# A decoder layer on eight cores: selected query stacks, a three-bank ring and row maxima split on GpSimd

## The chip, the cores and the metric

The kernel runs on one Trainium2 chip, on all eight cores at once. Each core takes one of the eight sequences of the batch, with its own copy of all weights, and no core talks to another. The metric is the device time of the slowest core in microseconds (us): the median of three runs of the kernel before is 164.41 us (164.2 to 164.41).

## The reference

One post-layernorm decoder layer on x (8, 512, 256) with a context of the same shape. It has three parts, each followed by a residual sum and a layernorm over the 256 features:

```python
x = layernorm(x + attn(x))          # 16 heads of 16, linear attention: (elu(q)+1), (elu(k)+1),
                                    # k and v through a latent of 64
x = layernorm(x + xattn(x, ctx))    # 16 heads of 16, softmax(q k^T / 4) v over 512 context tokens
x = layernorm(x + ffn(x))           # 4 experts, top 2: relu(Wi x + B_e A_e x) Wo, LoRA rank 4
```

The change lies almost wholly in the second part, where for each head `scores = q @ k.T / 4`, `attn = softmax(scores)`, `out = attn @ v`.

## The kernel before, in words

Every engine has its own program in one block, and semaphores written out by hand order them; the order of the instructions on each engine is the order in the source.

**Stacks.** Scores are wanted at float32 accuracy from bf16 products. The projected queries and keys are split in three bf16 parts each (high, middle, low), and six products of parts are summed by stacking them along the contraction: `QS` and `KS` hold, for each head, 6 x 16 = 96 partitions by 512 tokens. The projections leave the features of a head scattered over the partitions (the weights are permuted by `by_feature` so that feature d of the heads lies side by side), and DMAs on the SP queue copy each part to its places in the stacks: `stack_K` six DMAs of 256 KB, `stack_Q` six of 128 KB for each half of the features (heads with even slots are c = 0, odd ones c = 1).

**Two passes over the scores.** The 16 heads go in four groups (g) of four (j). The maximum pass works on tiles: tile n is one head and one block of 128 queries, `max_scores` multiplies stacks to 128 x 512 scores in PSUM, and VectorE's `row_max` reduces them to 128 negated maxima. There are 64 tiles. After each eight tiles (two heads, number k) the maxima are split in three bf16 parts by four small VectorE operations (`split_max`), transposed by TensorE (`max_rows`) and copied by ScalarE (`rows_copy`) into partitions 96 to 98 of `QS`; the same partitions of `KS` hold ones. The score pass works in 32 pairs p (two heads, one block of 128 keys): `scores` multiplies 99 rows, so that it yields scores minus maxima; ScalarE takes the exponential; `values` multiplies by V, which has 16 value columns and 16 columns of ones for the denominators. Two pairs make one value unit u; its eight matmuls (four heads, two halves of the queries) are issued one half in each pair, six pairs behind the scores.

**Order in the pairs.** TensorE leads with 12 maximum tiles, then each pair issues its scores, its tiles (three in the first four pairs, then two), half a value unit, and at fixed pairs the transposes of maxima (`max_rows`) and of finished outputs (`out_rows` after pairs 15, 26, 31; `att2_columns` after 28). Maximum tiles alternate between PSUM banks 4 and 5 (`MX`); everything that is transposed shares bank 7 (`MB`).

**The first heads.** The first six tiles don't use the stacks: ScalarE writes masked keys `kmask` (the key projection under `headmask`), and TensorE multiplies whole queries by them in float32. From tile 6 on the stacks are used, and TensorE waits for all `KS` DMAs and the six `QS` DMAs of c = 0.

**GpSimd** makes the constants first, adds a bias to x, takes the low part of the keys, splits the second half of the queries, then splits the LoRA weights (`loraB`, 16 partitions by 1024) in four operations, issues six DMAs of them, and splits five of eight 512-column pieces of the FFN weights. The other three are VectorE's, at pair 30.

## Time and profile before

The profiled execution is that of the slowest core, core 1: a span of 165.2 us from the first to the last instruction. The eight cores have spans from 160.5 to 165.2 us.

| stretch (us from the start) | what runs |
|---|---|
| 0 to 28 | loads, linear attention |
| 28 to 40 | first layernorm, stacks of keys start, query projection |
| 40 to 50 | six early tiles, then a wait |
| 50 to 57.3 | tiles 6 to 11 |
| 57.3 to 104.7 | pairs 0 to 23, with the remaining 52 tiles |
| 104.7 to 118.7 | pairs 24 to 31 and the last values |
| 118.7 to 165.2 | output projection, second layernorm, FFN, third layernorm |

| engine | busy us | share of the span |
|---|---|---|
| TensorE | 143.6 | 87% |
| VectorE | 110.3 | 67% |
| ScalarE | 72.1 | 44% |
| GpSimd | 62.4 | 38% |

Busy time of TensorE is modelled at the end of a pipelined matmul, so two matmuls issued 0.22 us apart show as 0.60 us together; the distance between starts is what one costs. "PEclk" is the share of TensorE's full clock of 2.4 GHz that was granted; 0.50 is 1.2 GHz. What stands in brackets at the end of a row is the idle time of that engine just before, and whose result ended it.

### The profile page before, as it was taken

The numbers are of one execution on the slowest core, as the hardware profiler recorded it, in microseconds if no ns is written. First come the engines' busy times: TensorE is split into PE (matmuls) and PEld (weight loads), VectorE is DVE, ScalarE is ACT, GpSimd is POOL, SyncE is SP. The second block draws the span as 40 slices with busy tenths as digits, with TensorE's granted clock in tenths as the row PEclk, the third lists the DMA queues.
The fourth block names the chain that finished last, engine by engine and source line by source line (L and its number), as shares of the span: only waits on it lengthen the run. The fifth ranks groups of instructions, "written<-read, shape, count | busy, mean of one in ns | idle before, by whom it ended". The sixth has DMA issues, their size and how long they took to land.

```text
span 165.2 us, 2363 instructions; the slowest of 8 cores (160.5 to 165.2 us)
## 1 busy us (share of the span) xinstructions
PE 143.6 (87%) x869; PEld 74.0 (45%) x869; DVE 110.3 (67%) x253; ACT 72.1 (44%) x100; POOL 62.4 (38%) x73
## 2 busy tenths in 40 slices
PE   6599899999907998997798999999997998999910
PEld 2134566863302433331323333333573995689910
DVE  2064757854826489979788979538457184999891
ACT  3017406533000269774466687976313503655011
POOL 6974300740170007039999300000004600499432
PEclk9999999999995699999779999999999999999997
DMA  5996000899980004979400000000000000000003
GB/s 120 197 309 218 0 0 4 124 121 116 117 95 0 0 0 88 123 138 326 146 18 6 0 0 4 0 0 0 4 2 0 4 0 0 0 0 4 0 0 127
DMA packets 7417, 9.96 MB, mean 60 GB/s; under 512 B 1085, under 2 KB 5181, under 8 KB 7406
## 3 DMA queue, kind: packets, MB, share of 16 engines
q1 hardware_dynamic: 6510, 8.76, 27.7%
q10 hardware_dynamic: 704, 0.86, 2.1%
q0 software_dynamic: 192, 0.20, 0.5%
q8 instruction: 7, 0.11, 0.3%
q14 instruction: 4, 0.03, 0.1%
HBM read 5.94 MB, written 0.52 MB: 39 GB/s over the span
## 4 chain that ended last, share of the span: by engine, by line
PE 63%; DVE 18%; DMA 8%; ACT 3%; SPq 2%; POOL 2%; issue 2%; POOLq 0%; ACTq 0%; DVEq 0%
PE ps L1124 10%; PE ps L1085 8%; PE ps L1112 7%; PE ps L1231 7%; PE ps L1253 6%; DVE nm L767 5%; DMA w_dq<-in_attn_Wdq 4%; DMA QS<-q_part 4%; PE ps L976 3%; PE ps L991 3%; PE ps L970 3%; PE ps L1095 3%; DVE stats L655 3%; SPq L353 2%; PE ps L1149 1%
## 5 line engine op out<-in xcount | busy, mean ns | idle before, releaser
L767 DVE TENSOR_REDUCE nm<-ps 128x1 f32<-128x512 f32 x64 | 42.9, 687 | 13.7 <-PE ps L1085 12.5
L591 ACT ACTIVATE prob<-ps 128x1024 f32<-128x1024 f32 x32 | 32.7, 1024 | 13.3 <-PE ps L1112 12.6
L1085 PE MATMUL ps<-KS,QS 96*128 96x512 bf16 x58 | 23.6, 417 | 6.8 <-DMA QS<-q_part 4.4
L1124 PE MATMUL ps<-prob,V 128*32 128x256 f32 x256 | 20.1, 402 | 0.3 <-DVE O L849 0.3
L1112 PE MATMUL ps<-QS,KS 99*128 99x512 bf16 x64 | 19.7, 389 | 0.0
L411 POOL TENSOR_TENSOR rstd<-vareps,half 128x2 f32<-128x2 f32 x6 | 4.5, 751 | 39.6 <-DVE vareps L661 39.6
L1085 PEld LDWEIGHTS ps<-KS,QS 96*128 96x128 bf16 x58 | 5.7, 100 | 24.8 <-DVE nm L767 14.7
L487 POOL TENSOR_TENSOR hid_part<-prob,hid_part 128x512 fp32r<-128x512 f32 x7 | 11.9, 1736 | 11.5 <-ACT hid_part L516 11.5
L516 ACT ACTIVATE QS<-ps 3x1024 bf16<-3x1024 bf16 x7 | 7.1, 1017 | 20.2 <-PE ps L1095 20.2
L991 PE MATMUL ps<-warm 128*128 128x512 bf16 x41 | 13.7, 460 | 1.3 <-DVE warm L648 1.3
L1253 PE MATMUL ps<-w_out_part,hid_part 128*128 128x256 f32 x96 | 12.5, 289 | 0.0
L1231 PE MATMUL ps<-x2T_part,w_i_part 128*128 128x256 f32 (+1 forms) x72 | 12.5, 327 | 0.0
L1253 PEld LDWEIGHTS ps<-w_out_part,hid_part 128*128 128x128 f32 x96 | 12.0, 189 | 0.3
L1124 PEld LDWEIGHTS ps<-prob,V 128*32 128x32 f32 x256 | 5.6, 109 | 12.3 <-issue 8.1
L1231 PEld LDWEIGHTS ps<-x2T_part,w_i_part 128*128 128x128 f32 x72 | 10.2, 190 | 1.2 <-issue 0.2
L944 DVE TENSOR_TENSOR prob<-prob,O 128x512 f32<-128x512 f32 x8 | 7.8, 974 | 0.3
L1112 PEld LDWEIGHTS ps<-QS,KS 99*128 99x128 bf16 x64 | 5.5, 99 | 5.0 <-issue 1.9
L512 ACT ACTIVATE x<-x,shift,rstd 128x256 f32<-128x256 f32 x4 | 2.4, 600 | 12.0 <-POOL shift L415 12.0
L991 PEld LDWEIGHTS ps<-warm 128*128 128x128 bf16 x41 | 4.4, 112 | 6.8 <-issue 3.5
L401 POOL MEMSET KS<- 3x8192 bf16 x1 | 6.9, 6919 | 0.1
L693 DVE TENSOR_SCALAR headbias<-headmask,cols 128x8 f32<-128x8 f32 x1 | 2.5, 2485 | 6.2 <-DMA cols<-in_cols 6.2
L1095 PE MATMUL ps<-identb,nm_part 128*3 128x128 bf16 x64 | 5.3, 230 | 1.5 <-DVE nm_part L789 1.3
(181 smaller groups left out, 227.3 us busy)
## 6 DMA issues: line engine op xcount, KB each, us to landing
KS<-k_part SPq DMA_DIRECT2D x6, 256.0 KB, 8.3
QS<-q_part SPq DMA_DIRECT2D x12, 128.0 KB, 5.4
w_i<-in_ffn_WiT SPq DMA_DIRECT2D x1, 1024.0 KB, 5.9
w_out<-in_ffn_WoT SPq DMA_DIRECT2D x1, 1024.0 KB, 8.9
xT<-in_xT SPq DMA_DIRECT2D x2, 256.0 KB, 5.3
...
```

The source lines that it names most:

```text
L487: nc.gpsimd.tensor_tensor(hid_part[1][:, f % HID, :], hid[:, f, :], hid_part[0][:, f % HID, :].bitcast(F32), ALU.subtract).then_inc(hid_lo, 1)
L516: return nc.scalar.activation(dst, src, ACT.Copy)
L591: nc.scalar.activation(prob[:, u % PROBS, 2 * i:2 * i + 2, :], ps[:, SC[p % 2]:SC[p % 2] + 2, :], ACT.Exp, scale=SCALE).then_inc(exp_done, 1)
L767: nc.vector.reduce_max(nm[:, g % 2, t, j:j + 1], ps[:, MX[n % 2], :], AX_X, negate=True)\
L944: nc.vector.tensor_tensor(hid[:, f, :], hid[:, f, :], t2[:, f % 2, :], ALU.add).then_inc(h_ready, 1)
L991: nc.tensor.matmul(ps[:, bank, :], warm[:, 0:P], warm[:, :], start=True, stop=True)
L1085: nc.tensor.matmul(ps[:, MX[n % 2], :], QS[0:ROWS, slot(g, j), chunk(t)], KS[0:ROWS, slot(g, j), :], start=True, stop=True).then_inc(mx_do ...
L1095: last = nc.tensor.transpose(ps[ROWS:MROWS, MB, :].bitcast(BF16)[:, a * T + t * P:a * T + (t + 1) * P], nm_part[:, g % 2, t, :, 2 * i + a] ...
L1112: last = nc.tensor.matmul(ps[:, SC[p % 2] + a, :], KS[0:MROWS, head, chunk(kt)], QS[0:MROWS, head, :], start=True, stop=True)
L1124: last = nc.tensor.matmul(ps[32 * j:32 * j + 32, OB, queries], V[:, kt, GH * g + j, :], prob[:, u % PROBS, j, queries], start=(kt == 0 and ...
L1231: nc.tensor.matmul(ps[:, f % Z, ts], w_i_part[w][:, c * F + f * P:c * F + (f + 1) * P], x2T_part[a][:, c, ts], start=(n == 0 and c == 0 an ...
L1253: last = nc.tensor.matmul(ps[:, Z + j // 2, (j % 2) * D:(j % 2 + 1) * D], hid_part[a][:, f % HID, chunk(j)], w_out_part[w][:, f * D:(f + 1 ...
```

## The change

- **First query stacks by selection.** Constant 0/1 matrices `pick` (three parts, four heads, 128 x 96) are made on GpSimd. Three accumulated matmuls for each of the first four heads (`pick_part`) gather a head's rows of the three query parts into 96 partitions of PSUM, and ScalarE copies them into `QS` (`pick_copy`). The heads of group 0 no longer come by DMA: of c = 0 only the upper half of the partitions does. The masked keys and their float32 tiles go; all 64 tiles use the stacks, and tile 0 waits for all of `KS`.
- **Permutation.** `by_feature` now groups the heads by fours, so that a group's features lie in one half of the partitions. Each stacking DMA is split in two of half the size: 12 for `KS`, 6 for `QS` with c = 0 and 12 with c = 1.
- **Second query projection.** It moves from pairs 0 and 1 into the lead, after tiles 1 and 3. One warming matmul stands after each tile from 5 to 11, where there were two after each from 8 to 11.
- **Three-bank ring.** Banks 4, 5 and 7 are handed out in turn to tiles, transposed maxima, transposed outputs and columns. The last transposes move from bank 7 to bank 0, and the output projection first waits for the normalised outputs of group 2.
- **Whole value units.** The first 12 value units are issued whole, four matmuls of 512 columns every second pair, not eight of 256 spread over two.
- **Maxima split on GpSimd.** The splits k = 1 to 6 move from VectorE to GpSimd, interleaved with its FFN weight pieces. k = 1 is transposed four tiles later than before.
- **LoRA weights over 128 lanes.** `loraB` is 128 x 128, loaded and split early, and its six DMAs move from GpSimd's queue to SP's. `w_o2`, `loraB` and `w_ga` are loaded before the stacks.

```diff
+RING = (MX[0], MX[1], MB)
...
-        loraB = sb("loraB", [ER, F])
-        loraB_part = [sb(f"loraB_part{i}", [ER, F], BF16) for i in range(NSPLIT)]
+        loraB = sb("loraB", [P, ER * F // P])
+        loraB_part = [sb(f"loraB_part{i}", [P, ER * F // P], BF16) for i in range(NSPLIT)]
...
+            pick = [sb_early(f"pick{i}", [P, GH, ROWS], BF16) for i in range(NSPLIT)]
...
-        LAST_BANK = (MB, SC[1] + 1)
+        LAST_BANK = (SC[0], SC[1] + 1)
+        PICK_BANK = (1, 2, 3, 0)
...
-        AT_ONCE = (0, 1, HALVES - 1)
+        AT_ONCE = (0, HALVES - 1)
...
+        def split_of(k):
+
+            return (nm_split, AT_ONCE.index(k) + 1) if k in AT_ONCE else (nm_pool, k)
+
+
+        RING_ORDER = []
+
+        def in_ring(first, last):
+            for n in range(first, min(last, TILES)):
+                RING_ORDER.append(("max", n))
+                if n in ROWS_AFTER_TILE:
+                    RING_ORDER.append(("rows", ROWS_AFTER_TILE[n]))
+
+        in_ring(0, MAX_LEAD)
+        for p in range(PAIRS):
+            in_ring(MAX_TILES[p][0], MAX_TILES[p][2])
+            if p in ROWS_AFTER_PAIR:
+                RING_ORDER.append(("rows", ROWS_AFTER_PAIR[p]))
+            if p in OUT_AFTER:
+                RING_ORDER.append(("out", OUT_AFTER.index(p)))
+            if p == COLUMNS_AFTER:
+                RING_ORDER.append(("columns", 0))
+        RING_BANK = {what: RING[at % len(RING)] for at, what in enumerate(RING_ORDER)}
...
+            load(loraB[:, :], d["ffn_BT"], loraB_in)
+            load(w_o2[:, :, :], by_chunk("xattn_WoT"), w_o2_in)
+            load(w_ga[:, :, :], by_chunk("ffn_WgA"), w_ga_in)
...
             def stack_K(part, signal):
                 sp.wait_ge(signal, C)
                 for t in range(NTERM):
-                    if K_PART[t] == part:
-                        sp.dma_start(KS[t * DH:(t + 1) * DH, :, :], k_part[part][:, :, :]).then_inc(KS_in, 16)
+                    for a in range(2):
+                        if K_PART[t] == part:
+                            sp.dma_start(KS[t * DH:(t + 1) * DH, a * HL:(a + 1) * HL, :],
+                                         k_part[part][a * P // 2:(a + 1) * P // 2, :, :]).then_inc(KS_in, 16)
 
             def stack_Q(c, part, signal, count):
                 sp.wait_ge(signal, count)
                 for t in range(NTERM):
-                    if Q_PART[t] == part:
-                        sp.dma_start(QS[t * DH:(t + 1) * DH, c:H:C, :], q_part[part][:, c, :]).then_inc(QS_in[c], 16)
+                    for a in range(1 - c, 2):
+                        if Q_PART[t] == part:
+                            sp.dma_start(QS[t * DH:(t + 1) * DH, a * HL + c:(a + 1) * HL:C, :],
+                                         q_part[part][a * P // 2:(a + 1) * P // 2, c, :]).then_inc(QS_in[c], 16)
...
+            sp.wait_ge(setup_pool, SETUP_LORA)
+            for t, w in enumerate(K_PART):
+                sp.dma_start(lora_k[t * DH:(t + 1) * DH, :], loraB_part[w][:, :]).then_inc(lora_in, 16)
+
+            sp.wait_ge(QS_in[1], 16 * 2 * NTERM)
+            sp.wait_ge(mx_free, NT * (GH - 1) + 1)
...
+            for i in range(NSPLIT):
+                step(nc.gpsimd.memset(pick[i][:, :, :], 0.0))
+            by_head = ident[:, 0:P // 2].rearrange("p (d j) -> p j d", j=GH)
+            for t, part in enumerate(Q_PART):
+                step(nc.gpsimd.tensor_copy(pick[part][:, :, t * DH:(t + 1) * DH], by_head))
...
+            pool.wait_ge(loraB_in, 16)
+            step(nc.gpsimd.tensor_copy(loraB_part[0][:, :], loraB[:, :]))
+            step(nc.gpsimd.tensor_tensor(loraB[:, :], loraB[:, :], loraB_part[0][:, :], ALU.subtract))
+            step(nc.gpsimd.tensor_copy(loraB_part[1][:, :], loraB[:, :]))
+            step(nc.gpsimd.tensor_tensor(loraB_part[2][:, :], loraB[:, :], loraB_part[1][:, :], ALU.subtract))
...
-                pool.dma_start(lora_k[t * DH:(t + 1) * DH, :], loraB_part[w][:, :]).then_inc(lora_in, 16)
-
+            def split_max(k):
+
+                g, i = k // 2, k % 2
+                js = slice(2 * i, 2 * i + 2)
+                whole = nm[:, g % 2, :, js]
+                high, middle, low = (nm_part[:, g % 2, :, a, js] for a in range(NSPLIT))
+                at = 3 * (k - 1)
+                if g >= 2:
+                    pool.wait_ge(rows_done, k - 3)
+                pool.wait_ge(mx_free, HT * (k + 1))
+                nc.gpsimd.tensor_copy(high, whole).then_inc(nm_pool_step, 1)
+                pool.wait_ge(nm_pool_step, at + 1)
+                nc.gpsimd.tensor_tensor(whole, whole, high, ALU.subtract).then_inc(nm_pool_step, 1)
+                pool.wait_ge(nm_pool_step, at + 2)
+                nc.gpsimd.tensor_copy(middle, whole).then_inc(nm_pool_step, 1)
+                pool.wait_ge(nm_pool_step, at + 3)
+                nc.gpsimd.tensor_tensor(low, whole, middle, ALU.subtract).then_inc(nm_pool, 1)
+
+            split_max(1)
+            split_max(2)
             for i, (raw, high, low, arrived) in enumerate(PIECES[:POOL_PIECES]):
+                if i in (0, 1, 3, 4):
+                    split_max((3, 4, None, 5, 6)[i])
...
-            act.wait_ge(bias_ready, 1)
-            for j in range(EARLY_HEADS):
-                nc.scalar.activation(kmask[:, j, :], ps[:, 0, :], ACT.Identity, bias=headbias[:, j:j + 1],
-                                     scale=headmask[:, j:j + 1]).then_inc(kmask_ready, 1)
...
-                nc.scalar.activation(q2[:, c, :], ps[:, bank, :], ACT.Identity, bias=b_q2[:, c:c + 1])\
-                    .then_inc(q2_ready, 1)
                 nc.scalar.activation(q_part[0][:, c, :], ps[:, bank, :], ACT.Identity, bias=b_q2[:, c:c + 1])\
                     .then_inc(qhi_ready, 1)
+
+            def pick_copy(j):
+                act.wait_ge(picked, j + 1)
+                copy(QS[0:ROWS, slot(0, j), :], ps[0:ROWS, PICK_BANK[j], :]).then_inc(pick_ready, 1)
...
+            for j in range(GH):
+                pick_copy(j)
+            Q_high(1, OB)
+            nc.scalar.activation(q2[:, 1, :], ps[:, OB, :], ACT.Identity, bias=b_q2[:, 1:2]).then_inc(q2_ready, 1)
...
-                    elif done >= 0 and done not in AT_ONCE and 1 <= since <= 4:
-                        split_max(done, since - 1)
...
+            def pick_part(j, part):
+
+                ins = nc.tensor.matmul(ps[0:ROWS, PICK_BANK[j], :], pick[part][:, j, :], q_part[part][:, 0, :],
+                                       start=(part == 0), stop=(part == NSPLIT - 1))
+                if part == NSPLIT - 1:
+                    ins.then_inc(picked, 1)
+
+
+            taken = []
+
+            def take(kind, at, released, count):
+
+                if len(taken) >= len(RING):
+                    pe.wait_ge(*taken[-len(RING)])
+                assert RING_ORDER[len(taken)] == (kind, at)
+                taken.append((released, count))
+                return RING_BANK[kind, at]
...
+                bank = take("max", n, mx_free, n + 1)
+                if n == 0:
+                    pe.wait_ge(KS_in, 16 * 2 * NTERM)
+                if g == 0 and t == 0:
+                    pe.wait_ge(pick_ready, j + 1)
+                if n == GH * NT:
                     pe.wait_ge(QS_in[0], 16 * NTERM)
                 if n == C * GH * NT:
-                    pe.wait_ge(QS_in[1], 16 * NTERM)
-                nc.tensor.matmul(ps[:, MX[n % 2], :], QS[0:ROWS, slot(g, j), chunk(t)], KS[0:ROWS, slot(g, j), :],
+                    pe.wait_ge(QS_in[1], 16 * 2 * NTERM)
+                nc.tensor.matmul(ps[:, bank, :], QS[0:ROWS, slot(g, j), chunk(t)], KS[0:ROWS, slot(g, j), :],
...
-            def values(u, halves=(0, 1)):
+            def values(u):
                 g, kt = u // KT, u % KT
                 if kt == 0 and g:
                     pe.wait_ge(o_copied, g)
                 pe.wait_ge(exp_done, KT * (2 * g + 1) + kt + 1)
-                for h in halves:
-                    queries = slice(h * T // 2, (h + 1) * T // 2)
-                    for j in range(GH):
-                        last = nc.tensor.matmul(ps[32 * j:32 * j + 32, OB, queries], V[:, kt, GH * g + j, :],
-                                                prob[:, u % PROBS, j, queries], start=(kt == 0 and h == 0),
-                                                stop=(kt == KT - 1), skip_group_check=True)
-                if halves[-1] == 1:
-                    last.then_inc(pv_done, 1)
+                for j in range(GH):
+                    last = nc.tensor.matmul(ps[32 * j:32 * j + 32, OB, :], V[:, kt, GH * g + j, :],
+                                            prob[:, u % PROBS, j, :], start=(kt == 0), stop=(kt == KT - 1),
+                                            skip_group_check=True)
+                last.then_inc(pv_done, 1)
...
-            keep_warm(SC[1], 4)
             pe.wait_ge(V_ready, 2)
             pe.wait_ge(kr_ready, 2)
-            pe.wait_ge(q2_ready, 1)
-            maxima(0, EARLY + 2)
-            for n in range(EARLY + 2, MAX_LEAD):
-                maxima(n, n + 1)
-                keep_warm(SC[1], 2)
             pe.wait_ge(setup_pool, SETUP_K)
-            pe.wait_ge(qr_ready, 1)
+            pe.wait_ge(qhi_ready, 1)
+            for j in range(GH - 1):
+                pick_part(j, 0)
+            pe.wait_ge(qmid_ready, 1)
+            for j in range(GH - 1):
+                pick_part(j, 1)
+            pe.wait_ge(qlo_ready, 1)
+            for j in range(GH - 1):
+                pick_part(j, 2)
+            maxima(0, 1)
+            for part in range(NSPLIT):
+                pick_part(GH - 1, part)
+            for n in range(MAX_LEAD):
+                if n:
+                    maxima(n, n + 1)
+                if n > GH:
+                    keep_warm(SC[1], 1)
+                if n in Q1_AFTER:
+                    project_half(OB, w_q2, x1T, chunk(1), Q1_AFTER.index(n), Q_done)
+            pe.wait_ge(pick_ready, GH)
             for p in range(PAIRS):
                 scores(p)
                 maxima(*MAX_TILES[p][0:2])
-                if p < C:
-                    project_half(OB, w_q2, x1T, chunk(1), p, Q_done)
-                if C < p < VALUES_LAG:
-                    pe.wait_ge(qhi_ready, C)
+                if p < VALUES_LAG:
+                    pe.wait_ge(q2_ready, 1)
                     keep_warm(OB, 2)
                 v = p - VALUES_LAG
                 if 0 <= v < 2 * (UNITS - KT):
-                    values(v // 2, (v % 2,))
+                    if v % 2 == 0:
+                        values(v // 2)
...
+            pe.wait_ge(att2_ready, NG - 1)
...
-    by_feature = lambda w: w.reshape(-1, HL, DH, *w.shape[1:]).swapaxes(1, 2).reshape(w.shape)
+    by_feature = lambda w: w.reshape(-1, 2, GH, DH, *w.shape[1:]).swapaxes(2, 3).reshape(w.shape)
...
-        "ffn_BT": a["ffn_B"].transpose(0, 2, 1).reshape(-1, a["ffn_B"].shape[1]),
+        "ffn_BT": a["ffn_B"].transpose(0, 2, 1).reshape(P, -1),
```

## Rows read from the trace of the kernel before

**Rows 1.** The page: chain that ended last by engine, and DMA share in 40 slices.
```profile
PE 63%; DVE 18%; DMA 8%; ACT 3%; SPq 2%; POOL 2%; issue 2%; POOLq 0%; ACTq 0%; DVEq 0%
DMA  5996000899980004979400000000000000000003
```
**Rows 2.** Windows: length; busy PE, PEld, DVE, ACT, POOL; PEclk; DMA share; GB/s.
```profile
50.00:57.30 7.30, 6.78 (x22) 2.43 (x23) 4.14 (x10) 1.02 (x1) 0.00 (x0) 0.53 0.00 0
72.40:91.10 18.70, 16.13 (x117) 5.21 (x116) 15.99 (x25) 11.09 (x12) 17.47 (x20) 0.91 0.41 124
91.10:104.70 13.60, 13.60 (x114) 4.57 (x113) 11.49 (x26) 10.25 (x12) 1.11 (x1) 1.00 0.00 1
```
**Rows 3.** Timeline, 28 to 62 us: start, length, engine, line, what [idle before].
```profile
28.38 4.51 SPq L347 DMA_DIRECT2D KS<-k_part  x6
...
40.25 0.75 DVE L804 SCALAR_TENSOR_TENSOR qexp<-ps,cols,q_part 128x512 f32<-128x512 f32 x1 [2.07 <-ACT q_part L564]
...
44.59 0.76 POOL L438 MEMSET stack<- 128x800 bf16 x1 [9.05 <-DMA KS<-k_part]
...
50.16 1.01 PE L1085 MATMUL ps<-KS,QS 96*128 96x512 bf16 x2 [4.38 <-DMA QS<-q_part]
```
**Rows 4.** The chain of waits in order of time: start, length, what.
```profile
52.14 0.85 PE ps L991 x2
...
60.62 0.86 PE ps L976 x2
...
95.90 0.54 PE ps L1095 x8
```
**Rows 5.** Timeline: the first matmuls of pairs 0, 4, 8 and 24.
```profile
57.34 0.60 PE L1112 MATMUL ps<-QS,KS 99*128 99x512 bf16 x2
...
66.02 0.60 PE L1112 MATMUL ps<-QS,KS 99*128 99x512 bf16 x2
...
72.35 0.60 PE L1112 MATMUL ps<-QS,KS 99*128 99x512 bf16 x2
...
104.74 0.60 PE L1112 MATMUL ps<-QS,KS 99*128 99x512 bf16 x2
```
**Rows 6.** Timeline, VectorE: seven reductions back to back.
```profile
63.19 4.36 DVE L767 TENSOR_REDUCE nm<-ps 128x1 f32<-128x512 f32 x7 [0.35 <-PE ps L1085]
```
**Rows 7.** Timeline, TensorE in pairs 20 and 21, and ScalarE's copy of outputs.
```profile
98.36 0.38 PE L1085 MATMUL ps<-KS,QS 96*128 96x512 bf16 x1
98.67 0.64 PE L1124 MATMUL ps<-prob,V 128*32 128x256 f32 x8
99.24 0.39 PE L1085 MATMUL ps<-KS,QS 96*128 96x512 bf16 x1
99.47 0.60 PE L1112 MATMUL ps<-QS,KS 99*128 99x512 bf16 x2
99.90 0.38 PE L1085 MATMUL ps<-KS,QS 96*128 96x512 bf16 x1
...
101.08 0.59 ACT L516 ACTIVATE O<-ps 128x512 f32<-128x512 f32 x1
```
**Rows 8.** Timeline, 73 to 80 us: a small VectorE operation beside GpSimd's.
```profile
73.80 2.15 POOL L462 TENSOR_TENSOR loraB<-loraB,loraB_part 16x1024 f32<-16x1024 f32 x1
...
74.70 1.28 DVE L783 TENSOR_TENSOR nm<-nm,nm_part 128x8 f32<-128x8 f32 x1
...
79.41 0.61 PE L1095 MATMUL ps<-identb,nm_part 128*3 128x128 bf16 x8 [1.30 <-DVE nm_part L789]
```
**Rows 9.** Groups by line and form: count; busy us, mean ns; idle before, releaser.
```profile
L591 ACT ACTIVATE prob<-ps 128x1024 f32<-128x1024 f32 x32 | 32.7, 1024 | 13.3 <-PE ps L1112 12.6
L516 ACT ACTIVATE QS<-ps 3x1024 bf16<-3x1024 bf16 x7 | 7.1, 1017 | 20.2 <-PE ps L1095 20.2
...
L424 POOL TENSOR_TENSOR k_part<-kf,k_part 128x512 bf16<-128x512 f32 x2 | 2.3, 1157 | 10.9 <-ACT k_part L516 10.9
L415 POOL TENSOR_TENSOR shift<-nmean,rstd 128x2 f32<-128x2 f32 x6 | 1.7, 276 | 0.9
```

106 lines of the change are left out of this document (32 added, 74 removed).

## The prediction

> **What bounds the kernel now.** I read the page's chain first: TensorE carries 63% of it, VectorE 18% and DMA 8% [rows 1]. So no engine's busy share decides alone; the place does. The timeline and the windows give four places.
>
> First, the wait for stacks. The key stacks are issued from 28.38 us and have landed at 44.59, when GpSimd's wait for them ends; TensorE's first stacked tile starts only at 50.16, after 4.38 us of idling for the query stacks [rows 3]. The clock then falls: between 50.0 and 57.3 the granted clock is 0.53 of full [rows 2]. With x us at 0.50 and the rest at 1.00, (1 - 0.53) / 0.5 x 7.3 gives 6.9 us at 1.2 GHz. Two warming matmuls take 0.85 us there, 0.43 each [rows 4]. Pair 0 starts at 57.34 [rows 5].
>
> Second, pairs 0 to 7 (57.34 to 72.35, 15.0 us [rows 5]). Seven reductions back to back take 4.36 us, 0.623 each [rows 6]; I use 0.65 with gaps. Pairs 0 to 3 hold 12 tiles, 7.8 us, and last 8.68 us: VectorE sets their time, and the 0.9 us on top is the split of k = 1, done at once.
>
> Third, 72.4 to 91.1. TensorE is busy 16.13 of 18.7 us at a mean clock of 0.91 [rows 2]. The rows show why: a VectorE subtraction on 128 x 8 lasts 1.28 us and ends at 75.98, just when GpSimd's 16 x 1024 operation ends at 75.95; the transposes that wait for this kind of work start after 1.30 us of idling at 79.41 [rows 8].
>
> Fourth, 91.1 to 104.7. TensorE is busy 13.60 of 13.60 us and VectorE 11.49 [rows 2]: here TensorE binds.
>
> **The change part by part.**
>
> *Lead, up to pair 0.* Tile 0 now waits for the keys alone, 44.6 us. The splitting of `KS` DMAs leaves bytes and destinations alone; a price of 0 is my value, the bounds are 0 and a doubling, +16.2 us (28.38 to 44.6), which is a rival below. Before tile 0 nine selection matmuls and three copies must be done. Their input is one ScalarE operation earlier than the 40.25 of [rows 3], so near 39.6; three VectorE operations follow, the first 0.75 us long [rows 3], and no maxima stand between them. Selections have 512 columns like a tile, 0.23 us from start to start (99.24 to 99.47 [rows 7]); ScalarE's copies of 96 x 512 have no row and lie between 0.59 (a plain 128 x 512 copy [rows 7]) and 1.02 (twice the columns [rows 9]). That gives 42.4 plus at most 3.1, 45.5 at worst; I take 0.7 and three copies done by 44.5, hidden.
>
> From 44.6 TensorE has four tiles, three selections and the two projection halves before it runs into VectorE's pace. A half is 0.86 us at full clock [rows 4]. At 1.2 GHz that is 7 x 0.43 + 2 x 1.72 = 6.45 us, at 2.4 GHz 3.2. TensorE is idle for most of 39 to 44.6, as it was in the 4.38 us before 50.16, so I expect the fall again, and take it as low for 5 us after 44.6, between nothing and the 6.9 of before: 5.0 us do 5.0 of the 6.45, the rest takes 0.7, 50.3. Then VectorE: four reductions after 0.4 us of latency (53.3), the split of k = 0 at once (0.9, 54.2), transposes 0.6, ScalarE's copy 1.02 [rows 9] and hand-overs 0.2: pair 0 at **56.0**, 1.3 us earlier than 57.34. At full clock throughout VectorE sets it: eight reductions from 45.0, 50.9, then the same 2.7: 53.6, 3.7 earlier. Low throughout: tile and warming matmul 0.86 a tile, 58.1, 0.8 later.
>
> *Pairs 0 to 7.* The split of k = 1 leaves VectorE (-0.9). The query projection leaves pairs 0 and 1, where VectorE hid it. The transposes of k = 1 now come four tiles later, in pair 3, and pair 4 must wait for ScalarE's exponential and copy (1.02 each [rows 9]): that is the 7.8 us that VectorE needs for 12 tiles anyway. Value units, below, give 0.2 in pairs 6 and 7. I take **1.0 us**, 14.0 for 15.0; bounds 0 and 1.4.
>
> *Whole value units.* In the steady pair the tile before the values is 0.31 us from start to start, and the values 0.57 (98.36, 98.67, 99.24), while a tile before scores costs 0.23 [rows 7]. Per half unit the array work is two rounds of 256 columns, 2 x 0.22 = 0.44, so 0.57 - 0.44 + 0.31 - 0.23 = 0.21 us is changing over to the narrow form and back. A whole unit pays that once: -0.21 us for each of 12 units, 2.5 us in all, 1.7 of it for the eight in pairs 8 to 23. If 512 columns in four groups don't overlap as 256 do, the gain is 0.
>
> *Pairs 8 to 23* (72.35 to 104.74, 32.4 us [rows 5]). A steady pair is 1.54 us (98.36 to 99.90 [rows 7]); 16 of them, four sets of transposes (0.54 each [rows 4]) and one of outputs, taken as long, make 27.3 us. So 5.1 us of the 32.4 are stalls and low clock of the third place. They go if the small operations leave VectorE: the reductions stay, and these read PSUM. GpSimd's own work there shrinks, since the LoRA split moves into 10.9 us of idling [rows 9], and its DMAs go to SP. Then 27.3 - 1.7 = 25.6. Against that stand new stalls. After each transposition of maxima the pair that follows has no values (0.88 us): ScalarE copies (1.02) and takes an exponential (1.02 [rows 9]), and the next pair's scores wait some 0.3 us, three times (the fourth is covered by the output transposes). And the value unit that opens a new group follows the output copy (0.59 [rows 7]) by only one short pair: 0.6 us, twice. Together 2.1: 27.7 us, **4.7 us** less.
>
> *The split on GpSimd* is four operations of 0.1 (hand-over) + 0.28 (L415, 128 x 2 [rows 9]), 1.5 us. Queued behind it is an FFN piece, and it may queue behind one: two operations of at most 1.16 each (L424, the same 128 x 512 [rows 9]), 2.3 us. TensorE asks for the maxima five tiles after the last one, at least 5 x 0.65 = 3.3 us. The order puts one piece, or two, between splits that are eight tiles (5.2 us) apart: hidden, unless the pieces' input is late. On SP six LoRA DMAs now stand before those loads, but the second projection, which ended its second half behind 60.62 [rows 4], is done by 50.3, so the loads go out earlier too: 0, with a bound of +1.
>
> *Ring.* In 91.1 to 104.7 there is no idling to remove; it lets tiles run ahead over the longer value block: 0, bounds -0.5 and +1. *Selection constants:* nine small GpSimd operations of 0.1 to 1 us in front of 10.9 us of idling: 0. *Early loads:* DMA is idle in slices 5 and 6 [rows 1]: 0.
>
> *Pairs 24 to the projection.* ScalarE's exponentials take 1.02 a pair [rows 9] against some 1.1 of TensorE, and copies stand between; four units are saved 0.2 each and the output copy before pair 30 is earlier: **0.6 us**, bounds 0 and 1.2. Everything after is untouched.
>
> Sum: 1.3 + 1.0 + 4.7 + 0.6 = 7.6 us. Against the profiled span of 165.2 that is 157.6. The runs' median, 164.41, lies 0.8 below this span; what lies outside the span has no row. Carried over: **156.8 us**.
>
> **The rivals.**
>
> *The clock stays up in the lead.* For it: before the fall TensorE idled 4.38 us on end [rows 3], and now the idling comes in pieces, nine selections between them. Against it: 2.1 us of work in the 5.6 from 39.0 to 44.6. Pair 0 at 53.6: 2.4 us less, 154.4.
>
> *The loop keeps half its losses.* A long value block, an odd pair without values and a copy that both wait for leave TensorE idle in small pieces, and the clock falls again, as it did between 72.4 and 91.1 [rows 2]. A fall of 3.4 us ((1 - 0.91) / 0.5 x 18.7) costs 1.7, the stalls around it as much: 160.2. The Trainium skill, "TensorE: Matmul & The Clock Gate", section "A second HAM failure mode: psum-queue depth-cycling", describes such a kernel: cycling through PSUM banks, small idling between groups, a clock that swings. The trace shows the swing beside stalls of over 1 us, none where TensorE was busy 13.60 of 13.60.
>
> *Halves as slow as wholes (slower than before).* If a stacking DMA of 64 partitions takes as long as one of 128, the keys need 16.2 us more and land at 60.8; the lead then ends 16.2 us later, 156.8 + 16.2 = 173.0. It decides from +7.6 us on. For it: the 16.2 us are transfer and not issue, 4.51 us [rows 3]. Against it: the same bytes for the same destinations. The Trainium skill, "DMA: Bandwidth & Descriptors", section "Rules for kernel authors", says that transfers to disjoint partition halves are spread over all 16 engines and serialise; by that the halves take half each, and the sum is the one above. No run yet shows it.
>
> *No gain.* ScalarE, with 1.02 us per pair and copies, takes TensorE's place at 2.0 us a pair (1.73 above, 27.7 / 16, and 7.6 / 32): 164.4.
>
> **How the numbers follow.** Forecast 0.58 (155.0 to 159.0 from the bounds of its terms), clock up 0.14, half the losses 0.19, slow halves 0.05, no gain 0.04. Range 153.0 to 161.2: it holds the first three and leaves out what none of them reaches, some 0.13. About 0.2% is the least that these runs tell from no change. Faster: 0.58 + 0.14 + 0.19 = 0.91, less 0.01 for an undershoot, 0.90; the no-gain case splits into same 0.03 and slower 0.01; with the slow halves and the undershoot, slower 0.07.
>
> **What would show it.** The lead: tile 0 at 44.6 and pair 0 near 56 by the start that core has. Pair 4: 7.8 us after pair 0. Value units: eight matmuls each, one change-over. No small VectorE operation of over 0.2 us between pairs 4 and 23, and pairs 8 to 23 in 27 to 28 us at full clock. The forecast is wrong if the keys land later than 16.2 us after their issue, if TensorE waits on GpSimd's splits, or if scores wait for ScalarE by more than 2 us in all.

## The result and the profile after

The changed kernel takes 159.55 us (median of four runs, 158.65 to 161.1) against 164.31 beside it: a ratio of 0.9656, 95% interval 0.9580 to 0.9732. The forecast was 156.8, its range 153.0 to 161.2. It is faster, 2.75 us less so than predicted. All ratios here compare fast runs only, leaving out executions in a slower state, and are not the quotients of the medians beside them. The changed kernel was run once more beside experiments e5 to e7:

> The changed kernel once more, beside the single parts. Theory: the time is the slowest core's span plus 1.7 us, in this kernel as in the one before, so the spans end at 156.9 to 158.2 and the time at 158.6 to 160, 0.966 of the kernel before. Rival: what lies outside the span differs from run to run, and the time stands to the span otherwise.

Measured: 159.25 us, ratio 0.9634 (0.9572 to 0.9697), the slowest cores' spans 157.2 to 157.6. The theory holds.

Three lines of the page of the changed kernel, from its slowest core (core 7): the span, the chain that ended last by engine, the DMA share in 40 slices. They answer to [rows 1].
```profile
span 156.9 us, 2145 instructions; the slowest of 8 cores (155.2 to 156.9 us)
PE 60%; DVE 12%; DMA 9%; ACT 8%; SPq 5%; issue 2%; POOL 1%; ACTq 0%; POOLq 0%; DVEq 0%
DMA  4899100699932325920000000000000000000003
```
VectorE's share of the chain fell from 18 to 12%, ScalarE's rose from 3 to 8%.

Windows of the same core, columns as in [rows 2]: two stretches of the lead, then pairs 8 to 23 in two halves.
```profile
43.10:51.30 8.20, 5.95 (x21) 2.19 (x21) 7.12 (x13) 1.86 (x3) 6.86 (x10) 1.00 0.29 60
51.70:55.00 3.30, 3.30 (x12) 1.18 (x10) 2.09 (x4) 1.02 (x1) 0.00 (x0) 0.50 0.34 106
...
68.60:82.70 14.10, 13.28 (x82) 4.34 (x83) 10.50 (x17) 10.55 (x12) 7.05 (x14) 1.00 0.01 1
82.70:96.80 14.10, 13.29 (x84) 4.33 (x82) 10.54 (x19) 10.12 (x11) 5.23 (x12) 1.00 0.00 1
```
The clock stays up after the keys (1.00) and is at its lower level for a while only after 51.7. In the loop it is up throughout, yet TensorE is idle for 0.8 us in each 14.1.

The lead on the timeline (start, length, engine, line), which answers to [rows 3] and the first line of [rows 5].
```profile
43.05 0.39 PE L1133 MATMUL ps<-KS,QS 96*128 96x512 bf16 x1 [2.37 <-DMA KS<-k_part]
43.11 0.76 POOL L482 MEMSET stack<- 128x800 bf16 x1 [9.41 <-DMA KS<-k_part]
...
47.90 1.15 POOL L495 TENSOR_TENSOR qexp<-qT,q_part 128x512 f32<-128x512 f32 x1 [0.68 <-ACT qT L637]
...
49.12 0.61 POOL L497 CAST q_part<-qexp 128x512 bf16<-128x512 f32 x1
49.23 0.52 DVE L825 CAST nm_part<-nm 128x8 bf16<-128x8 f32 x1
49.79 0.17 DVE L828 TENSOR_TENSOR nm<-nm,nm_part 128x8 f32<-128x8 f32 x1
49.81 1.17 POOL L499 TENSOR_TENSOR q_part<-qexp,q_part 128x512 bf16<-128x512 f32 x1
49.99 1.01 DVE L831 CAST nm_part<-nm 128x8 bf16<-128x8 f32 x1
51.04 0.17 DVE L834 TENSOR_TENSOR nm_part<-nm,nm_part 128x8 bf16<-128x8 f32 x1
...
51.35 0.78 PE L1143 MATMUL ps<-identb,nm_part 128*3 128x128 bf16 x8 [2.30 <-DVE nm_part L834]
...
54.17 1.04 PE L1160 MATMUL ps<-QS,KS 99*128 99x512 bf16 x2
```
Tile 0 starts as the keys land (43.05; they were issued from 26.54, so 16.5 us after). The new thing stands at 49.2 to 51.2: the split of k = 0. Its casts last 0.52 and 1.01 us and end where GpSimd's operations beside them end (49.73 and 50.98); the two that fall into a gap last 0.17. TensorE waits 2.30 us for it, and then the clock falls.

Pairs 15 and 18 to 22 on TensorE and ScalarE's copy of the maxima's rows, which answer to [rows 7].
```profile
81.73 0.60 PE L1133 MATMUL ps<-KS,QS 96*128 96x512 bf16 x2
82.46 0.66 PE L1179 MATMUL ps<-ident,O 128*128 128x128 f32 x4
...
86.23 0.38 PE L1133 MATMUL ps<-KS,QS 96*128 96x512 bf16 x1
86.54 1.07 PE L1170 MATMUL ps<-prob,V 128*32 128x512 f32 x8
87.53 0.39 PE L1133 MATMUL ps<-KS,QS 96*128 96x512 bf16 x1
87.86 0.61 PE L1143 MATMUL ps<-identb,nm_part 128*3 128x128 bf16 x8
88.40 0.61 PE L1160 MATMUL ps<-QS,KS 99*128 99x512 bf16 x2
88.84 0.60 PE L1133 MATMUL ps<-KS,QS 96*128 96x512 bf16 x2
89.57 0.60 PE L1160 MATMUL ps<-QS,KS 99*128 99x512 bf16 x2
...
91.55 0.60 PE L1160 MATMUL ps<-QS,KS 99*128 99x512 bf16 x2
...
93.81 1.06 PE L1170 MATMUL ps<-prob,V 128*32 128x512 f32 x8 [0.58 <-ACT O L573]
...
88.50 1.02 ACT L573 ACTIVATE QS<-ps 3x1024 bf16<-3x1024 bf16 x1 [0.94 <-PE ps L1143]
```
A whole unit takes 0.99 us from start to start (86.54 to 87.53). After transposes two tiles take 0.73 to the next scores (88.84 to 89.57) where 0.43 is usual: the scores wait 0.30 for ScalarE. In pair 15 the output transposes stand behind those tiles, and they wait the same 0.30 (81.73 to 82.46). The unit that opens a group waits 0.58 for the copy of the outputs.

Two groups of the page by line, which answer to [rows 9]: the exponentials, and the first cast of the splits on GpSimd.
```profile
L645 ACT ACTIVATE prob<-ps 128x1024 f32<-128x1024 f32 x32 | 31.9, 1023 | 11.0 <-PE ps L1160 10.9
L513 POOL CAST nm_part<-nm 128x8 bf16<-128x8 f32 x6 | 1.1, 190 | 27.0 <-DVE nm L812 27.0
```
Four such operations make a split, about 1.0 us with the gaps.

Stages of all runs, worked out from the first matmuls of pairs 0, 8 and 24 and the last value matmul on the timeline; medians over the eight cores of the profiled execution, in us, in brackets the range over cores where it is wide. "24 to values" ends where the last value matmul starts, and "rest" runs from there to the end of the span.

```
                     to pair 0        pairs 0-7       pairs 8-23      24 to values  rest
before               53.9 (52.0-57.3) 15.0            33.0 (31.1-35.0) 13.6         46.9
after                52.8 (51.5-54.2) 14.7 (14.0-15.2) 28.2            13.1         47.1
predicted, core 1    56.0 (for 57.3)  14.0 (for 15.0) 27.7 (for 32.4)  -0.6         0
e1 split on GpSimd   52.4 (50.3-55.0) 14.0            28.2             13.1         47.0
e2 query later       51.6 (50.2-52.6) 14.0            28.2             13.1         47.0
e3 half units        53.7 (51.6-56.7) 14.8 (14.0-15.1) 27.7            13.6         46.8
e4 stacks by DMA     60.0 (58.9-61.2) 14.0 (14.0-15.3) 28.2            13.1         47.0
e5 two banks         53.0 (51.5-54.6) 15.2 (15.0-15.7) 28.8            13.1         47.0
e6 splits on VectorE 53.4 (51.4-54.0) 15.9 (15.3-16.4) 28.7 (28.2-29.2) 13.1        47.0
e7 LoRA alone        53.5 (52.1-55.9) 15.0            28.0 (27.7-28.5) 13.6         46.9
e8 outputs earlier   51.9 (51.1-53.9) 15.0 (14.0-15.1) 27.0            12.5         47.0
e9 rows earlier      53.2 (51.9-54.0) 14.4 (13.7-15.0) 28.1            13.3         47.1
e10 warm at keys     51.9 (51.4-54.5) 14.9 (14.0-15.1) 28.2            13.1         47.1
e11 four together    51.3 (50.1-52.7) 14.0 (13.7-14.4) 25.8            12.7         47.0
```

### The profile page after: what moved, and what is told of

Its sections match the earlier page's. It is cut to its first block, busy times and chain, and to the rows that moved or that the text cites. A ratio compares the mean times of both kernels' runs of the same rounds, so it can differ in the third digit from the quotient of the medians.

```text
span 156.9 us, 2145 instructions; the slowest of 8 cores (155.2 to 156.9 us)
## 1 busy us (share of the span) xinstructions
PE 136.7 (87%) x748; PEld 70.5 (45%) x748; DVE 100.7 (64%) x227; ACT 71.4 (45%) x101; POOL 62.0 (40%) x100
## 4 chain that ended last, share of the span: by engine, by line
PE 60%; DVE 12%; DMA 9%; ACT 8%; SPq 5%; issue 2%; POOL 1%; ACTq 0%; POOLq 0%; DVEq 0%
PE ps L1170 10%; PE ps L1287 7%; PE ps L1160 7%; PE ps L1309 6%; PE ps L1133 6%; DMA KS<-k_part 6%; SPq L377 5%; DVE nm L812 4%; ACT QS L573 4%; DMA w_dq<-in_attn_Wdq 4%; PE ps L1017 3%; PE ps L1011 3%; PE ps L1143 3%; PE ps L1046 2%; DVE stats L707 2%
## 5 line engine op out<-in xcount | busy, mean ns | idle before, releaser
L812 DVE TENSOR_REDUCE nm<-ps 128x1 f32<-128x512 f32 x64 | 41.0, 686 | 14.6 <-PE ps L1133 14.6
L645 ACT ACTIVATE prob<-ps 128x1024 f32<-128x1024 f32 x32 | 31.9, 1023 | 11.0 <-PE ps L1160 10.9
L1133 PE MATMUL ps<-KS,QS 96*128 96x512 bf16 x64 | 22.9, 390 | 2.5 <-DMA KS<-k_part 2.4
L1170 PE MATMUL ps<-prob,V 128*32 128x512 f32 x128 | 16.8, 604 | 1.6 <-ACT O L573 1.1
L544 POOL TENSOR_TENSOR hid_part<-prob,hid_part 128x512 fp32r<-128x512 f32 x7 | 11.9, 1736 | 11.5 <-ACT hid_part L573 11.5
L573 ACT ACTIVATE QS<-ps 3x1024 bf16<-3x1024 bf16 (+1 forms) x11 | 9.3, 862 | 14.4 <-PE ps L1143 9.6
L1133 PEld LDWEIGHTS ps<-KS,QS 96*128 96x128 bf16 x64 | 6.3, 99 | 20.2 <-DVE nm L812 11.8
L1032 PE MATMUL ps<-warm 128*128 128x512 bf16 x42 | 14.1, 438 | 1.2 <-DVE warm L700 1.2
L513 POOL CAST nm_part<-nm 128x8 bf16<-128x8 f32 x6 | 1.1, 190 | 27.0 <-DVE nm L812 27.0
L1287 PEld LDWEIGHTS ps<-x2T_part,w_i_part 128*128 128x128 f32 x72 | 10.2, 190 | 1.2 <-issue 0.2
L736 DVE SCALAR_TENSOR_TENSOR qT<-qexp,qT 128x512 f32<-128x512 f32 x2 | 1.4, 693 | 12.6 <-ACT qexp L578 12.6
## 6 DMA issues: line engine op xcount, KB each, us to landing
w_out<-in_ffn_WoT SPq DMA_DIRECT2D x1, 1024.0 KB, 10.9
```

Source lines behind the costliest of these rows:

```text
L544: nc.gpsimd.tensor_tensor(hid_part[1][:, f % HID, :], hid[:, f, :], hid_part[0][:, f % HID, :].bitcast(F32), ALU.subtract).then_inc(hid_lo, 1)
L573: return nc.scalar.activation(dst, src, ACT.Copy)
L645: nc.scalar.activation(prob[:, u % PROBS, 2 * i:2 * i + 2, :], ps[:, SC[p % 2]:SC[p % 2] + 2, :], ACT.Exp, scale=SCALE).then_inc(exp_done, 1)
L812: nc.vector.reduce_max(nm[:, g % 2, t, j:j + 1], ps[:, RING_BANK["max", n], :], AX_X, negate=True)\
L1032: nc.tensor.matmul(ps[:, bank, :], warm[:, 0:P], warm[:, :], start=True, stop=True)
L1133: nc.tensor.matmul(ps[:, bank, :], QS[0:ROWS, slot(g, j), chunk(t)], KS[0:ROWS, slot(g, j), :], start=True, stop=True).then_inc(mx_done, 1)
```

## The experiments

e1 to e4 ran on one chip, e5 to e7 with the repeat on another, e8 to e11 on a third. So ratios to the kernel before on the same chip are compared, and stages.

**The lead: e1, e2, e10, e4.** e1 moves the split of k = 0 to GpSimd, ahead of its query split:

```diff
-        AT_ONCE = (0, HALVES - 1)
+        AT_ONCE = (HALVES - 1,)
...
+            split_max(0)
             c = C - 1
             pool.wait_ge(qhi_ready, C)
```

> The changed kernel with the first split of maxima (k = 0) also on GpSimd, ahead of its query split. Theory: in the changed kernel VectorE's split of k = 0 takes 2.0 us (49.23 to 51.2) because GpSimd's query split runs beside it, TensorE idles 2.3 us, and the clock falls after that. Four small GpSimd operations take about 1.0 us, so the transposes start about 1.0 us earlier, VectorE's reductions go on meanwhile, and without the fall pair 0 comes 1.0 to 2.0 us earlier after the landing of the keys; time 157 to 158.6 against 159.55. Rival: the lead is set by VectorE's reductions and the fall comes anyway; then the time moves by less than 0.4 us.

Measured: 156.89 us, ratio 0.9507 (0.9450 to 0.9564), a little under the 157 to 158.6 that the theory gave. e2 leaves the split on VectorE and only holds GpSimd back:

```diff
             pool.wait_ge(q2_ready, 1)
+            pool.wait_ge(nm_split, 1)
             nc.gpsimd.tensor_tensor(qf[:, c, :], q2[:, c, :], ...
```

> The changed kernel with the split of k = 0 left on VectorE, but GpSimd's query split waits until it is done. If the two engines hinder each other, the split takes some 0.9 us instead of 2.0 and pair 0 comes 1.0 to 1.9 us earlier, as with the split on GpSimd. If the place of the split alone matters, its operations stay at 2.0 us and nothing moves. The query split then ends about 2 us later; its stacks are not needed before pair 8, so that costs 0.

Measured: 157.96 us, ratio 0.9558 (0.9476 to 0.9640), and on the timeline of e2 (core 0):
```profile
49.90 0.17 DVE L826 CAST nm_part<-nm 128x8 bf16<-128x8 f32 x1
50.11 0.17 DVE L829 TENSOR_TENSOR nm<-nm,nm_part 128x8 f32<-128x8 f32 x1
50.31 0.17 DVE L832 CAST nm_part<-nm 128x8 bf16<-128x8 f32 x1
50.52 0.17 DVE L835 TENSOR_TENSOR nm_part<-nm,nm_part 128x8 bf16<-128x8 f32 x1
50.83 0.61 PE L1144 MATMUL ps<-identb,nm_part 128*3 128x128 bf16 x8 [1.12 <-DVE nm_part L835]
```
The same four operations on the same engine: 0.17 us each, 0.8 in all, for 2.0. TensorE waits 1.12 instead of 2.30. So it is GpSimd's work beside them, not the engine that they run on, that holds them up. In both kernels the clock no longer falls behind this wait on any core. From tile 0 to pair 0 there are now two levels: in e2 8.9 us on four cores and 10.6 on the other four, in e1 9.2 and 10.9; in the changed kernel it was 10.2 to 11.9. Two windows of e2, first on core 0, then on core 1, show what parts the levels:
```profile
43.50:46.80 3.30, 3.30 (x6) 1.13 (x5) 1.80 (x3) 0.20 (x1) 2.71 (x4) 0.50 0.01 1
...
43.50:46.80 3.30, 3.30 (x12) 1.53 (x12) 2.41 (x4) 0.59 (x1) 3.12 (x6) 1.00 0.32 41
```
On core 0 the clock fell at the key wait, to 1.2 GHz, and TensorE got through six matmuls while core 1 did twelve. One such fall costs 1.7 us, and in the profiled executions of e1 and e2 the slowest core has one.

e10 puts eight warming matmuls into the key wait of the changed kernel:

```diff
+            keep_warm(OB, 8)
             maxima(0, 1)
```

> The changed kernel with eight warming matmuls of 0.22 us between the selections and tile 0, where TensorE waits 2.4 us for the keys. Theory: the granted clock no longer falls at the key wait (it did on two to five of eight cores), but it still falls after the 2.3 us wait for the split of k = 0, so pair 0 moves by less than 0.5 us and the time stays within 0.5 of the changed kernel. Rival: the fall comes from the low load of the whole lead; then with it gone on all cores pair 0 comes 1 to 2 us earlier.

Measured: 158.63 us, ratio 0.9558 (0.9518 to 0.9597): some 1.2 us by the ratios, though the intervals of this ratio and the changed kernel's overlap. The clock fell at the keys on no core (in the profiled execution of the changed kernel on two), and behind the split it still fell on seven. Cores with two falls are gone. Such a core was the slowest in the profiled execution of the repeat (157.6 us), but not in the first one of the changed kernel, where it took 156.4 of 156.9. From tile 0 to pair 0 the median core takes 10.3 us, 11.0 in the changed kernel: more than the theory allowed, less than the rival.

e4 undoes the selections:

```diff
-                    for a in range(1 - c, 2):
+                    for a in range(2):
...
-            for j in range(GH):
-                pick_copy(j)
...
                 if n == 0:
                     pe.wait_ge(KS_in, 16 * 2 * NTERM)
-                if g == 0 and t == 0:
-                    pe.wait_ge(pick_ready, j + 1)
+                    pe.wait_ge(QS_in[0], 16 * 2 * NTERM)
```

> The changed kernel without the selections: all query stacks of the first half of the features come by DMA, and tile 0 waits for them. Before, the stacked tile started 5.6 us after the keys had landed. Theory: the lead is a chain of wait, twelve tiles at VectorE's pace and a split, so pair 0 comes 4.5 to 5.6 us later and the time rises as much, to 164 to 165. Rival: the later half of the lead (second query stacks, weights, clock) has slack to take it up; then under 2 us, below 161.5.

Measured: 165.60 us, ratio 1.0018 (0.9979 to 1.0056): all that the change gained is gone. Its tile 0 and the key landing (core 4):
```profile
43.25 0.76 POOL L482 MEMSET stack<- 128x800 bf16 x1 [9.40 <-DMA KS<-k_part]
...
49.35 1.01 PE L1128 MATMUL ps<-KS,QS 96*128 96x512 bf16 x2 [12.13 <-DMA QS<-q_part]
```
Tile 0 starts 6.1 us after the keys, half a microsecond later than expected; pair 0 is 7.2 later (60.0 for 52.8), since after 12.13 us of idling TensorE starts at the lower clock: two tiles take 1.01 us there, 0.60 at full clock. Without selections the first tiles cannot start at the key landing; the kernel before covered part of this wait with six tiles on masked keys. So the 7.2 us are not what the selections gained over that kernel: against it pair 0 moved by 1.1 us in the median (53.9 to 52.8).

**Pairs 8 to 23: e7, e6, e3, e5, e8, e9.** e7 is the kernel before with the LoRA part alone:

```diff
-        loraB = sb("loraB", [ER, F])
+        loraB = sb("loraB", [P, ER * F // P])
...
-                pool.dma_start(lora_k[t * DH:(t + 1) * DH, :], loraB_part[w][:, :]).then_inc(lora_in, 16)
+                sp.dma_start(lora_k[t * DH:(t + 1) * DH, :], loraB_part[w][:, :]).then_inc(lora_in, 16)
```

> The kernel before with the LoRA part of the change alone: weights over 128 lanes, split in GpSimd's early idle time, their DMAs on SP. Theory: half of the stalls of pairs 8 to 23 lie beside the LoRA operations (2.15 us each), half beside the weight pieces; pairs 8 to 23 go from 31.2 to 35.0 down to 29.5 to 31.5, the time by 1.0 to 2.5 us. Rival: the LoRA part carries the whole gain of this stage: down to 28.5 and by 4 us or more. Second rival: the weight pieces take its place under the same splits, and the time stays within 0.5 us.

Measured: 161.17 us, ratio 0.9747 (0.9670 to 0.9824), on a chip where the changed kernel had 0.9634. The first rival holds: the stage takes 28.0 us, with the splits of maxima still on VectorE, two banks and half units, and the time falls by some 4.2 us by the ratio. e7 moves the LoRA split, its layout and its six DMAs at once, and loads `w_o2` and `w_ga` earlier; it doesn't part their shares. Windows of pairs 8 to 15 and 16 to 23 of e7 (core 4):
```profile
70.90:85.20 14.30, 14.13 (x115) 4.86 (x114) 12.34 (x26) 10.97 (x12) 7.90 (x9) 1.00 0.46 149
85.20:99.00 13.80, 13.80 (x116) 4.78 (x115) 11.69 (x26) 10.44 (x12) 1.27 (x1) 1.00 0.01 1
```
TensorE is busy 14.13 of 14.30 where it was 16.13 of 18.7 at a clock of 0.91 [rows 2]. GpSimd's weight pieces still run there (7.90 us), but none of them lasts the 2.15 of [rows 8]; the longest takes 1.27.

e6 is the changed kernel with the splits of k = 1 to 6 back on VectorE:

```diff
-            split_max(1)
-            split_max(2)
...
+                    elif done >= 0 and done not in AT_ONCE and 1 <= since <= 4:
+                        split_max(done, since - 1)
```

> The changed kernel with the splits of maxima k = 1 to 6 back on VectorE as before (k = 1 at once, the others one operation a tile); the LoRA split stays early. Theory: the stalls of the kernel before in pairs 8 to 23 came from small VectorE operations held up beside GpSimd's long ones; GpSimd's five weight pieces still run there, so pairs 8 to 23 grow from 28.2 to 30 to 32 us, pairs 0 to 4 by 0.9, and the time by 2.5 to 4.5 us. Rival: it was the LoRA split alone that held them up; then pairs 8 to 23 stay within 0.7 of 28.2, and the time grows by 0.9 at most.

Measured: 160.53 us, ratio 0.9728 (0.9654 to 0.9803). Pairs 8 to 23 take 28.7, within the rival's bound; pairs 0 to 7 take 1.2 more, which puts the time, 1.3 above the repeat, over the rival's 0.9. On its timeline (core 4):
```profile
72.11 1.27 POOL L507 TENSOR_TENSOR w_i_part<-w_i,w_i_part 128x512 fp32r<-128x512 f32 x1
...
72.33 1.06 DVE L806 TENSOR_TENSOR nm<-nm,nm_part 128x8 f32<-128x8 f32 x1
...
75.44 0.61 PE L1123 MATMUL ps<-identb,nm_part 128*3 128x128 bf16 x8 [0.92 <-DVE nm_part L812]
```
The weight pieces do hold up the small operations, at up to 1.06 us, and TensorE waits 0.92 and, once before, 0.65. Moving the splits is worth that, 0.5 us of the median in pairs 8 to 23, not the 5 us of the stage.

e3 puts the value units back into halves, one half a pair:

```diff
-                    if v % 2 == 0:
-                        values(v // 2)
+                    values(v // 2, (v % 2,))
```

> The changed kernel with value units issued in halves of 256 columns again, one half a pair. By the prediction's price, 0.21 us a unit, TensorE's work grows by 2.5 us, 1.7 of it in pairs 8 to 23; the two waits for the output copy (0.52 to 0.58) and the 0.3 us waits after transposes get shorter, so 1.0 to 2.5 us slower in all: 160.5 to 162. Rival: the stalls that whole units bring eat their gain; then 159.2 to 159.9.

Measured: 158.96 us, ratio 0.9639 (0.9595 to 0.9684): the same as with whole units. The rival holds: pairs 8 to 23 are 0.5 us shorter with halves, and from pair 24 to the end of the span it is 0.3 longer. The price itself was right: two steady pairs take 2.85 us with a whole unit (88.40 to 91.55 less the 0.30 of waiting) and 3.08 with two halves (82.35 to 83.89, twice), 0.23 a unit. The scores of two pairs of e3 on its timeline (core 3):
```profile
82.35 0.60 PE L1160 MATMUL ps<-QS,KS 99*128 99x512 bf16 x2
...
83.89 0.60 PE L1160 MATMUL ps<-QS,KS 99*128 99x512 bf16 x2
```

e5 undoes the ring:

```diff
-        RING_BANK = {what: RING[at % len(RING)] for at, what in enumerate(RING_ORDER)}
+        RING_BANK = {what: MX[what[1] % 2] if what[0] == "max" else MB for what in RING_ORDER}
...
-                    pe.wait_ge(*taken[-len(RING)])
...
+                if kind == "max" and at >= 2:
+                    pe.wait_ge(mx_free, at - 1)
```

> The changed kernel with the ring undone: tiles alternate between two banks, and rows, outputs and columns have the third. By the prediction the ring is worth 0 (bounds -0.5 and +1.0): within 0.4 us of the changed kernel, pairs 8 to 23 at 28.2 us. Rival: behind a value unit of 1.0 us the tiles need the third bank; VectorE then runs dry once a unit for some 0.2 us, pairs 8 to 23 take 29 to 30 and the time is 1 to 2 us longer.

Measured: 160.41 us, ratio 0.9693 (0.9612 to 0.9773). By the ratios alone this is not told from the changed kernel, by the stages it is: pairs 8 to 23 take 0.6 us more on all cores. Pairs 0 to 7 take 0.5 more in the median, but there the ranges over cores overlap. 28.8 us lies below the rival's 29 to 30 and above what the prediction gave; the rival's wait is there. On the timeline of e5 (core 4):
```profile
72.06 0.90 PE L1135 MATMUL ps<-KS,QS 96*128 96x512 bf16 x2
72.80 0.60 PE L1162 MATMUL ps<-QS,KS 99*128 99x512 bf16 x2
```
These two tiles stand in the pair behind a value unit. From their start to the next scores it takes 0.74 us, where the changed kernel takes 0.43.

e8 moves the copies of the outputs ahead:

```diff
-                    if p == 8 * g + 13:
+                    if p == 8 * g + 12:
...
-                if p == 29:
+                if p == COLUMNS_AFTER:
```

> The changed kernel with the copies of the attention outputs O moved ahead: on ScalarE by one exponential (after pair 8g + 12 instead of 8g + 13), on VectorE ahead of the copy of the attention columns. Theory: the value unit that opens a group waits 0.52 to 0.58 us for that copy, three times, and nothing covers it; pairs 8 to 23 go from 28.2 to 27.1, the last waits from 0.52 to under 0.1, and the time falls by 1.2 to 1.7 us. Rival: the copy then waits on ScalarE for the values, the next exponential comes late and the scores wait instead; then less than 0.5 us.

Measured: 157.39 us, ratio 0.9487 (0.9445 to 0.9530). The three waits are gone: 1.2 us in pairs 8 to 23 (27.0, 27.1 expected) and 0.6 after them. By the ratios the time fell by 2.4 us, more than the 1.2 to 1.7 expected; the stages show 1.8 of it, and the intervals are wide enough for the rest.

e9 moves the transposes of k = 2 to 6 two tiles ahead:

```diff
-        ROWS_AFTER_TILE = {HT * (k + 1) + (1 if k in AT_ONCE else 5): k for k in range(HALVES - 1)}
+        ROWS_AFTER_TILE = {HT * (k + 1) + (1 if k in AT_ONCE else 5 if k == 1 else 3): k for k in range(HALVES - 1)}
```

> The changed kernel with the transposes of maxima k = 2 to 6 three tiles after their last tile instead of five, so that a pair with values follows, not one without. Theory: the scores after them wait some 0.3 us for ScalarE's copy and exponential, three times in pairs 8 to 23, and a value unit would cover it: 28.2 goes to 27.3, the time falls by 0.7 to 1.2 us. Rival: GpSimd's splits are not done three tiles after the last maximum when a weight piece (1.9 us) stands ahead of them; then TensorE waits on them and nothing is gained, or up to 2 us is lost.

Measured: 159.21 us, ratio 0.9600 (0.9566 to 0.9633): nothing that can be told, and neither theory. Its values rows (core 3):
```profile
80.66 1.07 PE L1170 MATMUL ps<-prob,V 128*32 128x512 f32 x8 [1.04 <-ACT O L573]
95.05 1.07 PE L1170 MATMUL ps<-prob,V 128*32 128x512 f32 x8 [1.10 <-ACT O L573]
```
TensorE never waits for GpSimd's splits in this stage. Pairs 8 to 11 and 16 to 19 do get 0.3 us shorter, but ScalarE's copy of the rows (1.02) now stands right ahead of the copy of the outputs, and that wait doubles. One wait stood behind the other.

e11 puts e1, e8, e9 and e10 together.

> The changed kernel with all four: split of k = 0 on GpSimd ahead of its query split, eight warming matmuls before tile 0, outputs copied earlier, transposes of k = 2 to 6 two tiles earlier. If the parts add up: 2.4 us from the split (0.951 against 0.963 to 0.966 of the kernel before), 1.4 from the copies, 1.0 from the transposes and up to 1.5 from the clock on the slowest core, so 153 to 155 us, some 0.935 of the kernel before. Rival: the waits stand one behind the other (ScalarE in the loop above all); then no better than 155.5.

Measured: 153.70 us (153.15 to 154.40), ratio 0.9258 (0.9219 to 0.9297). With the outputs copied first, the earlier transposes are worth 1.1 us in pairs 8 to 23 (25.84 against 26.98). The window of pairs 8 to 23 (core 3) and the wait that is left in the lead:
```profile
67.10:92.90 25.80, 25.80 (x165) 8.59 (x164) 21.23 (x35) 21.22 (x23) 12.28 (x26) 1.00 0.05 17
...
50.34 0.61 PE L1144 MATMUL ps<-identb,nm_part 128*3 128x128 bf16 x8 [1.38 <-DVE nm L813]
```
The window shows no idle time of TensorE there. On five of eight cores the clock still falls near 50 us, behind the 1.38 us wait. This version beats both kernels.

## Why the prediction came out as it did

The sum came near; the last step did not. The span was predicted at 157.6 us, and the slowest cores of the runs compared end at 156.9 to 158.2. **The step that failed is the carrying over to the runs' time**: "the runs' median, 164.41, lies 0.8 below this span ... carried over". In each of 86 executions with both figures on record, of both kernels and of the experiments, the time is the slowest core's span plus 1.68 to 1.80 us. So the span of 165.2 stood for a time of about 166.9, an estimate, since that execution's own time is not on record. It lies 2.5 us above the median run, and 0.9 to 1.1 above this kernel's medians on the chips of the experiments (165.76 to 166.03): the profiled execution had a late slowest core (pair 0 at 57.3 on core 1, 53.9 in the median of the eight cores). With 1.7 added instead of 0.8 taken off, 157.6 gives 159.3. That is 2.5 of the 2.75 us.

That the sum met the span is in part luck. On the profiled core of the changed kernel the keys landed at 43.05, 1.5 us earlier than the 44.6 of core 1, which no term of the sum foresaw, and this made up for pairs 0 to 23 taking 1.0 us longer there than forecast (14.5 for 14.0, 28.2 for 27.7). In the median over the cores the span fell by 6.2 us (162.05 to 155.85), not by the 7.6 of the sum.

The misses inside the sum, part by part:

- **Key stacks.** They landed 16.5 us after their issue, for 16.2: right, and the slow-halves rival is out. The selections were hidden, as predicted: tile 0 waited for the keys alone. e4 shows what they spare against waiting for the DMAs of these stacks, 7.2 us at pair 0.
- **Lead.** Pair 0 comes 11.1 us after tile 0 on the profiled core, 11.4 predicted: the size was right, the mechanism was not. The forecast let the clock fall at the key wait; on this core it stayed up, the eighth reduction ended at 49.2, 6.15 us after tile 0 instead of 8.7, and then came what no part of the text had, the split of 2.0 us beside GpSimd's query split and the fall behind it. The prediction put the split at 0.9 us, its price from the old place. It had the collision in its own rows [rows 8], but did not ask what the moved query projection brings GpSimd to do at that moment.
- **Pairs 0 to 7.** 0.3 us of the 1.0 came. The 14.0 predicted is reached in e1 and e2 on all cores; in the changed kernel the fall behind the split reaches into the first pairs.
- **Pairs 8 to 23.** 27.7 predicted, 28.2 measured; 4.7 us less predicted, 4.8 in the medians. The new stalls were named in place and size: from start to start the two units behind an output copy come 0.59 and 0.65 us late (0.6 predicted), and ScalarE costs 0.30 each time. But it does so four times, not three: the output transposes in pair 15 were to cover the fourth, and wait for it instead. Together 2.4 us for the 2.1 predicted, the stalls ate the 1.8 us that eight whole units save, so that e3 runs as fast. But the cause of the gain was put in the wrong part: "They go if the small operations leave VectorE". They go when the LoRA part leaves (e7, 28.0); moving the small operations as well adds half a microsecond here (e6). GpSimd's split took 1.0 us for the 1.5 predicted, and TensorE waited for none of them.
- **Ring.** Taken at 0, with bounds of -0.5 and +1; it is worth 0.6 us in pairs 8 to 23 on all cores (e5), since behind a unit of 0.99 us the tiles want the third bank.
- **Pairs 24 to the projection.** 0.6 predicted; from pair 24 to the end of the span 0.4 measured (60.5 to 60.1).
- **A slip in the lead.** Eight reductions of 0.65 from 45.0 end at 50.2, not at 50.9. With that, the rival of the clock that stays up would have been 153.7 us instead of 154.4.

Of the rivals, the clock in the lead went neither way that was listed: up at the keys on most cores, down behind the split. In the loop the clock does not swing (1.00 in both windows) although stalls of 0.3 to 0.6 us are left. So the swing that was weighed there after the Trainium skill, "TensorE: Matmul & The Clock Gate", section "A second HAM failure mode: psum-queue depth-cycling", is not seen here.

The collision of VectorE and GpSimd shows in three places: beside the LoRA split [rows 8], at the split of k = 0, and in e6. In each a cast or a two-input operation of VectorE on 128 x 8 takes up to 2.0 us (core 4 of the kernel before) instead of 0.17, while the reductions beside the same GpSimd work keep their 0.69. The Trainium skill, "SBUF — State Buffer", section "Who interferes with whom", says that VectorE's fast copies and casts, and its operations with two inputs in SBUF, share a port pair with GpSimd, that the loser is blocked for the whole instruction, and that reductions never contend. The trace agrees: both casts of 0.52 and 1.01 us end within 0.03 us of the GpSimd operation beside them.

What stays open: why the clock falls behind a wait of 1.38 us on five cores in e11 and on none behind the same wait in e1. In e1 four cores had had their fall at the keys, the other four had none. Open too is how the gain of e7 is shared between the shorter split, its earlier place and its DMAs.
